# Unread products on TensorE, and another cut of the LSTM chunks, in a graph, LSTM and batch-norm kernel

**Profile.** One profiled execution on the slowest core, in us unless ns is written; L12 is line 12 of the kernel. 1 busy time (PEld: TensorE's weight loads), 2 busy tenths in 40 slices (PEclk: granted clock), 3 DMA queues, 4 the chain that ended last, 5 costly groups with the idle time before them and its releaser, 6 DMA issues.

```text
span 451.4 us, 6027 instructions
## 1 busy us (share of the span) xinstructions
PE 422.5 (94%) x2012; PEld 325.6 (72%) x2012; DVE 350.4 (78%) x789; ACT 308.9 (68%) x569; POOL 84.8 (19%) x159
## 2 busy tenths in 40 slices
PE   6899999997999999999999999999989994996994
PEld 4788888876878878999998887778756651443662
DVE  3359998898787779696877666999969984885884
ACT  3476667767768567675858555637789995880676
POOL 8000000000000000000000000228657720003783
PEclk9999999999999999999999999999999996998998
DMA  7311111200000000000000000011022300000355
GB/s 219 126 48 36 36 48 46 71 0 1 0 2 1 0 1 0 1 1 0 1 0 2 0 1 1 0 48 46 1 64 78 93 2 0 0 0 1 94 142 139
DMA packets 27144, 15.28 MB, mean 34 GB/s; under 512 B 1155, under 2 KB 26666, under 8 KB 27114
## 3 DMA queue, kind: packets, MB, share of 16 engines
q1 hardware_dynamic: 26306, 13.05, 10.0%
q0 software_dynamic: 736, 1.84, 1.2%
q10 hardware_dynamic: 72, 0.02, 0.0%
HBM read 10.70 MB, written 4.19 MB: 33 GB/s over the span
## 4 chain that ended last, share of the span: by engine, by line
PE 70%; DVE 13%; ACT 12%; issue 3%; POOL 1%; DMA 1%; ACTq 0%; DVEq 0%; POOLq 0%
PE bank L553 8%; PE bank L554 8%; PE bank L555 8%; PE bank L881 6%; PE bank L565 5%; PE bank L567 5%; PE bank L566 5%; ACT hid L932 4%; PE bank L894 4%; ACT x L758 3%; PE bank L359 3%; PE bank L354 3%; PE bank L348 3%; PE bank L365 3%; PE bank L892 3%
## 5 line engine op out<-in xcount | busy, mean ns | idle before, releaser
L611 ACT ACTIVATE gate<-bank,gate_bias 128x512 f32<-128x512 f32 (+1 forms) x182 | 114.6, 668 | 51.1 <-PE bank L567 51.1
L802 POOL TENSOR_TENSOR h_sum<-H_hi,H_lo 128x512 f32<-128x512 f32 x16 | 21.3, 1338 | 282.5 <-DVE H_lo L673 273.2
L553 PE MATMUL bank<-H_hi,w_hi 128*128 128x512 f32 (+1 forms) x182 | 71.5, 393 | 2.1 <-DVE H_lo L502 1.3
L554 PE MATMUL bank<-H_lo,w_hi 128*128 128x512 f32 (+1 forms) x182 | 71.3, 392 | 0.0
L555 PE MATMUL bank<-H_hi,w_lo 128*128 128x512 f32 (+1 forms) x182 | 71.2, 391 | 0.0
L641 DVE TENSOR_TENSOR cell_in<-gate,gate 128x512 f32<-128x512 f32 (+1 forms) x32 | 21.5, 671 | 37.8 <-ACT gate L611 37.8
L565 PE MATMUL bank<-state_hi,w_hi 128*128 128x512 f32 (+1 forms) x128 | 49.1, 383 | 0.2 <-DVE state_lo L673 0.2
L567 PE MATMUL bank<-state_hi,w_lo 128*128 128x512 f32 (+1 forms) x128 | 48.8, 381 | 0.0
L566 PE MATMUL bank<-state_lo,w_hi 128*128 128x512 f32 (+1 forms) x128 | 48.8, 381 | 0.0
L617 ACT ACTIVATE cell_tanh<-cell 128x512 f32<-128x512 f32 (+1 forms) x50 | 30.5, 609 | 20.3 <-DVE cell L651 17.9
L553 PEld LDWEIGHTS bank<-H_hi,w_hi 128*128 128x128 f32 x182 | 34.3, 188 | 10.0 <-DVE H_lo L502 1.7
(11 more groups left out here) (138 smaller groups left out, 873.5 us busy)
## 6 DMA issues: line engine op xcount, KB each, us to landing
xs<-in_x_dram SPq DMA_DIRECT2D x16, 256.0 KB, 2.8
xr<-in_x_dram SPq DMA_DIRECT2D x16, 256.0 KB, 2.7
out_dram<-normed SPq DMA_DIRECT2D x16, 256.0 KB, 2.3
w_nat<-in_L_gnn_Wih_dram POOLq DMA_DIRECT2D x3, 256.0 KB, 4.7
w_nat<-in_L_gnn_Whh_dram POOLq DMA_DIRECT2D x3, 256.0 KB, 4.7
w_nat<-in_L_gnn_Wih_dram SPq DMA_DIRECT2D x1, 256.0 KB, 3.5
w_nat<-in_L_gnn_W_dram POOLq DMA_DIRECT2D x2, 128.0 KB, 2.8
wg<-in_L_gnn_Wg_dram SPq DMA_DIRECT2D x2, 64.0 KB
```

What stands on the lines that cost most here:

```text
L553: nc.tensor.matmul(ps, w_hi[p - 1][0][:, g, :], in_hi, start=True, stop=False)
L554: nc.tensor.matmul(ps, w_hi[p - 1][0][:, g, :], in_lo, start=False, stop=False)
L611: nc.scalar.activation(gate[x][g][:, 0:n], gate_bank_of(x, g)[:, 0:n], FUNCS[g], bias=gate_bias[:, j:j + 1]).then_inc(gates_out[x], 1)
```

**Timings so far.**

| stretch, us | stage | PE busy | DVE | ACT | POOL | granted PE clock |
|---|---|---|---|---|---|---|
| 6 to 8 | start | 1.75 of 2 | 0.00 | 1.52 | 2.00 | 1.00 |
| 125 to 310 | LSTMs | 183.93 of 185 | 144.01 | 121.09 | 10.56 | 1.00 |
| 380 to 385 | second pass begins | 5.00 of 5 | 2.20 | 3.27 | 0.00 | 0.79 |
| 390 to 395 | second pass | 5.00 of 5 | 4.18 | 4.40 | 0.00 | 1.00 |
| 410 to 415 | second batch norm | 2.46 of 5 | 1.48 | 0.56 | 1.94 | 0.78 |
| 415 to 420 | third pass begins | 5.00 of 5 | 2.92 | 0.76 | 2.71 | 0.88 |
| 425 to 430 | third pass | 5.00 of 5 | 4.04 | 4.11 | 4.46 | 1.00 |

**Reference program.**

```python
# layer 0: two graph convolutions, then LSTMs over windows of 1, 2, 3 and 4 steps, each overwriting h
h = relu(einsum('ts,bsh->bth', adj, x @ Wg0 + bg0))
h = relu(einsum('ts,bsh->bth', adj, h @ Wg1 + bg1))
for p in range(1, 5):
    nw = T // p
    wins = h[:, :nw * p, :].reshape(B * nw, p, H)
    last = lstm_last(Wih[p-1], Whh[p-1], bih[p-1], bhh[p-1], wins)   # zero state, gates i, f, g, o
    h = h.at[:, arange(nw) * p + (p - 1), :].set(last.reshape(B, nw, H))
x = layernorm(x + h)
# layer 1: normalised adjacency, a 128-256-128 perceptron with two batch norms over all rows
agg = einsum('nm,bmd->bnd', A_hat, x)
hid = relu(batchnorm(agg.reshape(-1, D) @ W1.T + b1, g1, be1))
o = batchnorm(hid @ W2.T + b2, g2, be2)
out = layernorm(x + o.reshape(B, T, D))
```

**Modification.** Products whose results nobody reads are put on TensorE: small ones (128 columns) in the first microseconds, six of 512 columns ahead of the second pass and four behind it. The chunks of the LSTMs are cut anew, written as windows x batches: some of the two-step chunks become 8x64 in place of 16x32, some of the three-step chunks 7x64 in place of 14x32, all of the four-step chunks 16x32 in place of 32x16. Their number and column counts stay. The wait for inputs is taken slot by slot, from a table of the pairs that wrote the windows.

```diff
-    half, quarter = B // 2, B // 4
-    p2 = [Windows(b0, half, w0, 16) for b0 in (0, half) for w0 in range(0, T // 2, 16)]
-    p3 = [Windows(b0, half, w0, 14) for b0 in (0, half) for w0 in range(0, T // 3, 14)]
-    p4 = [Windows(b0, quarter, 0, T // 4) for b0 in range(0, B, quarter)]
+    half = B // 2
+    p2 = [Windows(b0, half, w0, 16) for b0 in (0, half) for w0 in (0, 16)] + [Windows(0, B, w0, 8) for w0 in range(32, T // 2, 8)]
+    p3 = [Windows(0, B, w0, 7) for w0 in range(0, 28, 7)] + [Windows(b0, half, 28, 14) for b0 in (0, half)]
+    p4 = [Windows(b0, half, w0, 16) for b0 in (0, half) for w0 in (0, 16)]
...
+        def pe_busy_small(count):
+
+            for n in range(count):
+                nc.tensor.matmul(spare[:, 0:128], ones[:, :], ones[:, :], start=True, stop=True)
+
+        def pe_busy(target, count):
+
+            for n in range(count):
+                nc.tensor.matmul(target[:, :], ident[:, :], x1[:, 0:NB, :].rearrange("p b d -> p (b d)"), start=True, stop=True)
+
...
                 if j == 1:
+                    pe_busy_small(2)
                     pe.wait_ge(small_in, 32)
...
+            pe.wait_ge(ones_made, 1)
+            pe_busy_small(4)
             pe.wait_ge(adj_in, 16)
...
             nc.tensor.transpose(bank[0][:, 256:384], a_norm[:, :], ident[:, :]).then_inc(prep_made, 1)
+            pe_busy_small(2)
             pe.wait_ge(act_prep, 1)
...
+        WRITTEN_BY = {4: ((1, 1), (1, 1)), 5: ((2, 2), (2, 2)), 6: ((3, 3), (3, 3)), 7: ((5, 5), (6, 5)), 8: ((5, 5), (6, 6))}
+
+        def wait_inputs(pe, q, x):
+            p, chunks = PAIRS[q]
+            if p == 2:
+                pe.wait_ge(p1_out, (chunks[x].b0 + chunks[x].nb) // NB)
+            else:
+                for y in range(SLOTS):
+                    pe.wait_ge(state_out[y], STEPS_BEFORE[WRITTEN_BY[q][x][y] + 1])
...
-                batches = max(ch.b0 + ch.nb for ch in chunks)
-                if p == 2:
-                    pe.wait_ge(p1_out, batches // NB)
-                else:
-                    last = max(n for n in range(q) if PAIRS[n][0] == p - 1 and any(ch.b0 < batches for ch in PAIRS[n][1]))
-                    for y in range(SLOTS):
-                        pe.wait_ge(state_out[y], STEPS_BEFORE[last + 1])
...
+                        if step == 0:
+                            wait_inputs(pe, q, x)
                         pe_inputs(pe, q, step, x)
...
+            pe_busy(agg2_bank[0], 6)
             for c in range(CHUNKS):
                 second_pass(c)
+            pe_busy(agg2_bank[1], 4)
```

**Outcome.** The edit saved 1.4% of the run time.

The kernel after took 448.24 us, median of four runs (447.71 to 449.0), beside 454.62 us for the kernel before on the same chip, median of four (453.4 to 455.41). The ratio is 0.9863, 95% interval 0.9834 to 0.9893: by the ratio about 6.2 us faster. The profiled execution after took 448.55 us, its span is 446.6 us. The two profiled executions are 4.85 us apart, less than the medians are: the profiled execution of before was the fastest of its four.

A forecast was written before the change was run, and what follows sets the result against it. The prediction took TensorE to set the pace mostly where the change acts. Its terms, 1.7 + 0.7 + 1.0 + 0.5 us, summed to 3.9 us saved, so 450.2 us, with an 80% range of 447.5 to 453.0.

The forecast's parts named there:

- First batch norm: Gap before the second pass: six unread products fill it, the clock stays up, about 1.7 us go.
- Second batch norm: Gap of 3.91 us before the third pass: four unread products fill 3.5 of it, taken as 0.7 us.
- Start: First microseconds: earlier TensorE work brings full speed forward, loads and unread products take part back, 1.0 us gained.
- Chunks: LSTMs: longer runs in gathered inputs win 1.5 us, a new wait at the first four-step pair costs about 1; net 0.5.

**Why the prediction was right in direction and range, and where its sum was too small.**

The prediction was 450.2 us with a range of 447.5 to 453.0; the kernel took 448.24. It said that TensorE's clock falls while TensorE waits at the batch norms, that unread products keep it up, and that the start and the chunks add a little. It summed 3.9 us; the change is worth 6.2 (ratio 0.9863, 0.9834 to 0.9893). The sum had the batch norms and the chunks too small and, by the timed runs, the start too large; these errors offset each other in part.

**Main cause: the clock at the two batch norms.** With the ten unread products of 512 columns put there alone, the kernel took 449.96 us against 454.44 before, ratio 0.9901 (0.9884 to 0.9918), 4.5 us or some 70% of the whole. With the new chunks alone it took 453.03 us, ratio 0.9961. The trace shows the mechanism. Before, TensorE stood still for 5.71 us, the granted clock fell to 0.50 and the 64 products of the second pass took 29.30 us; with the gap filled the clock stayed at 1.00, at 2.4 GHz rather than 1.2, and the same 64 took 27.73 us. Neither VectorE's nor ScalarE's chain of statistics became shorter: the second pass starts as long behind the first as before. Only the speed of the products that follow changed. The kernel before, in the first standstill and around the end of the second (a line has the length of the stretch, the busy times of TensorE's products, its weight loads, VectorE, ScalarE and GpSimd, then the granted clock):

```profile
376.00:378.00 2.00, 0.00 (x0) 0.00 (x0) 1.54 (x6) 0.29 (x1) 0.00 (x0) 0.50 0.00 0
...
410.00:412.00 2.00, 0.00 (x0) 0.00 (x0) 1.48 (x7) 0.29 (x1) 0.00 (x0) 1.00 0.00 0
412.00:414.00 2.00, 1.84 (x10) 1.57 (x10) 0.00 (x0) 0.27 (x1) 0.94 (x1) 0.71 0.03 8
414.00:416.00 2.00, 1.62 (x2) 0.83 (x3) 0.00 (x0) 0.00 (x0) 1.54 (x2) 0.50 0.00 0
```

**First batch norm: right.** That the products behind the gap would run at full speed was priced at 1.7 us; the second pass became 1.57 us shorter in the traces.

**Second batch norm: the term that was sized too small.** The prediction took 0.7 us, from one profiled execution. There the loss is short: in the trace about 0.9 us to the second mix (the products of the third pass that join o and x), and 1.2 us to the end. The clock was still 1.00 when TensorE resumed at 412.13 us and fell some 0.7 us later, so here the half speed falls on the work behind the standstill. But the loss is not the same in every execution. With the new chunks alone, two executions of the same kernel took 451.04 and 452.95 us; in the slower one the clock stayed at half for one more chunk of the third pass (products of 1.91 us in place of 1.05 and 1.02), and that accounts for 1.74 of the 1.91 us. In the three traces with all the unread products at the batch norms this loss is absent. The times lie closer together too, though they are fewer: the twelve with the new chunks alone within 3.5 us, the four or five of each kernel with all the unread products at the batch norms within 1.1 to 1.7. A price for the clock that is read from one trace is one draw. The Trainium skill, "TensorE: Matmul & The Clock Gate", Part 1, says that the hardware that watches activity runs free of the kernel, so that the point at which the clock changes moves from run to run; these executions agree that it moves, with half speed ending about 3.7 or 7.3 us after the first mixing product of the third pass.

**How much must be filled: not by length alone.** With half of the products, 3.13 us of standstill at the first batch norm left the clock at 1.00 and the second pass at 27.73 us, while after 2.19 us at the second it fell to about 0.5 and the first mix ran at half speed (1.70 and 1.95 us in place of 1.06 and 1.13). That is one execution; it shows that a smaller filling is not always enough. The full one left 0.56 and 0.48 us, and the clock held in all three traces that had it.

**Start: a gain that is not settled.** The prediction gave 1.0 us to earlier work on TensorE in the first microseconds, and the two traces of before and after do differ by 1.09. Yet the third group of graph-convolution products started at 13.78 and 13.88 us in two executions that had nothing added in the start, at 14.52, 14.75 and 15.01 in three others, and at 12.83, 13.73 and 14.45 with the added products. In two of these last three the early products did bring full speed by about 5 us. In one it lasted, and the third group came at 12.83; in the other TensorE waited 1.35 us for rows of biases, was at half speed again, and came to 14.45. In the timed runs the start's products are worth 0.4 us (449.96 to 449.55), with overlapping runs, so most of the 1.09 us between the two traces may be chance.

**Chunks: both halves right, the balance about twice as good.** The prediction had 1.5 us from longer runs of neighbouring elements less 1 us for a new wait at the first four-step pair. Gathered 512-wide products went from 404 to 400 ns, the 448-wide ones from 369 to 365. By the stages of the timelines of before and after the two-step LSTMs became 0.50 us shorter and the three-step ones 0.91, while the four-step one grew by 0.45, the wait of 0.75 us in it. Together that is 0.96 us by trace, and it repeats: from the first product behind the one-step LSTM to the first pass it is 213.0 to 213.1 us in all four traces with the old chunks and 212.0 to 212.3 in all four with the new. The timed runs say 0.9 to 2.6 us. Their middle, 1.8, holds more than the LSTMs; some of it may be the changing loss at half clock, which is not shown.

**What stays open.** By the traces the batch norms are worth 2.7 to 2.8 us, by the medians 4.5. The profiled execution of before was 1.0 us faster than its median, and that of the kernel with only the batch norms filled 0.75 us slower than its own; these two make up the difference. What before loses in its median executions was not traced: both of its traces had the short loss. The mean granted clock of each execution points to more half-speed time there. It was 0.984 and 0.987 in the two traced executions, but 0.980 or 0.981 in 16 of the 17 timed beside the experiments, which is some 3 to 6 us more at half clock, an estimate: twice the difference of the means, times the span of 452 us. The mean counts half clock while TensorE stands idle too, so how much of this costs time is argued and not shown.

**What to carry to other kernels.**

Where TensorE waits several microseconds for a chain on other engines and is the bottleneck right after, compare the same products in front of and behind the wait: a longer time at a lower granted clock is the price, and products nobody reads, long enough to leave well under a microsecond of the gap, take it away if they end before the chain does. Read that price from several executions, since one trace may hold the short or the long loss. And when two traces differ in a stretch whose code is the same in a third kernel, look at that third before crediting the change.

**What the runs showed of the hardware that was not expected.**

- The granted clock is recorded as 1.00 in the first microseconds while products run at half speed: eight products of 128 columns took 2.05 us at 4.24 us and 1.05 us at 14.75, both under a recorded 1.00. In the execution where full speed came early and was lost again, the record fell to 0.65 from 8 to 9 us and to 0.50 after that. The Trainium skill, "TensorE: Matmul & The Clock Gate", "Seeing it yourself" in Part 1, warns that the clock events of a trace can be unreliable; in the start of this kernel the durations of equal products tell the speed, and the recorded 1.00 ahead of its first change does not.
- With half of the unread products the clock fell to half after a standstill of 2.19 us, about 0.5 us after TensorE had resumed, and did not fall after one of 3.13 us in the same execution.
- Half speed as the third pass began ended about 3.7 us after its first mixing product in one execution and 7.3 us after it in another of the same kernel. At the first batch norm of the kernel before, the clock fell about 2 us into the standstill in one execution and 5.4 us into it in another, and the second pass took 29.30 and 29.27 us.
